# First expert mixture sorted by halves of the tokens, with part of its results combined beside the second half's experts

**Trace summary.** How to read it: one execution, slowest core, us unless ns; L and a number is a source line. 1 busy time by engine, 2 the same in 40 slices (tenths; PEclk the granted TensorE clock), 3 DMA queues, 4 the chain that set the end, 5 groups by cost and what they waited for, 6 DMA issues and landing times. The chain is left out here.

```text
span 1717.0 us, 26944 instructions
## 1 busy us (share of the span) xinstructions
PE 1259.3 (73%) x5977; PEld 894.7 (52%) x5978; DVE 837.3 (49%) x3407; ACT 766.2 (45%) x1922; POOL 612.5 (36%) x1055
## 2 busy tenths in 40 slices
PE   2444326398389999994578779999995994777775
PEld 1233215278268999994244434454442454666664
DVE  5777999675772222223367643444446336211111
ACT  3555526022284555542244445656555553523332
POOL 4666237000006656554566600000000000366675
PEclk9999756595599999997698889999997996688898
DMA  9200000003002222222111100000001332122221
GB/s 264 72 1 1 1 0 2 0 1 92 6 2 60 71 69 69 70 69 49 40 45 44 45 1 0 0 0 0 0 0 25 86 86 1 33 64 63 60 62 38
DMA packets 85698, 68.46 MB, mean 40 GB/s; under 512 B 18630, under 2 KB 74511, under 8 KB 85628
## 3 DMA queue, kind: packets, MB, share of 16 engines
q1 hardware_dynamic: 71228, 36.32, 8.7%
q0 software_dynamic: 14400, 31.39, 7.4%
HBM read 41.55 MB, written 26.64 MB: 40 GB/s over the span
## 5 line engine op out<-in xcount | busy, mean ns | idle before, releaser
L1432 POOL DMA_INDIRECT g_Z<-z,sitter x72 | 70.8, 983 | 543.5 <-SPq L1417 491.5
L1336 ACT ACTIVATE c_H<-ps,c_b 128x256 f32<-128x256 f32 x284 | 117.3, 470 | 132.9 <-PE ps L1365 132.0
L1280 POOL DMA_INDIRECT c_Z<-z,c_idx x142 | 138.5, 976 | 81.1 <-POOLq L1278 53.4
L1781 PE MATMUL ps<-BIG,w_ihT 128*128 x364 | 157.3, 581 | 5.2 <-ACTq L1794 5.2
L1569 POOL DMA_INDIRECT d_Y<-y,seat x128 | 130.4, 1019 | 77.6 <-issue 36.6
L1380 PE MATMUL ps<-w_dn,c_H 128*128 x1136 | 139.3, 276 | 2.1 <-issue 1.2
L1365 PE MATMUL ps<-c_ZT,c_w 128*128 128x256 f32 x568 | 136.4, 383 | 1.2 <-ACT c_ZT L1324 1.2
L1380 PEld LDWEIGHTS ps<-w_dn,c_H 128*128 128x128 f32 x1136 | 132.4, 192 | 4.2 <-issue 4.0
L1486 ACT ACTIVATE g_H<-ps,bias_cols 128x256 f32<-128x256 f32 x144 | 59.1, 471 | 133.0 <-PE ps L1523 92.2
L1781 PEld LDWEIGHTS ps<-BIG,w_ihT 128*128 128x128 f32 x364 | 70.2, 193 | 87.3 <-issue 87.3
L1462 DVE TENSOR_TENSOR g_ys<-ps,b_dn 128x128 f32<-128x128 f32 x72 | 17.6, 286 | 194.0 <-PE ps L1511 91.6
(11 more groups left out here) (498 smaller groups left out, 2765.2 us busy)
## 6 DMA issues: line engine op xcount, KB each, us to landing
y<-c_ys SPq DMA_DIRECT2D x71, 128.0 KB
z<-ZB SPq DMA_DIRECT2D x32, 256.0 KB, 2.7
z<-X SPq DMA_DIRECT2D x16, 256.0 KB, 4.2
c_Z<-z,c_idx POOLq DMA_INDIRECT x142
w_up<-in_L_ffn_W_dram SPq DMA_DIRECT2D x1, 2048.0 KB
w_dn<-in_L_ffn_W_dram SPq DMA_DIRECT2D x8, 256.0 KB
w_dn<-in_L_ffn_Wd_dram SPq DMA_DIRECT2D x8, 256.0 KB
d_Y<-y,seat POOLq DMA_INDIRECT x128
```

The source lines that it names most:

```text
L1280: pool.indirect_dma_start(Z[u][:, h, :], None, z, bass.IndirectOffsetOnAxis(ap=idx[h][u][:, 0:1], axis=0)).then_inc(fetched[u], 16)
L1336: act.activation(H[u][:, c, :], UP[u][c // 2][:, c % 2 * SLOT_TILE:(c % 2 + 1) * SLOT_TILE], ACT.Gelu, bias=(b1[u] if w_up is not None els ...
L1432: pool.indirect_dma_start(Z[t % DEPTH][h][:, :], None, z, bass.IndirectOffsetOnAxis(ap=k.sitter[:, t * HALVES + h:t * HALVES + h + 1], axis=0)
L1781: last = pe.matmul(view(k.ps[4 * u + j], wide, lanes), k.w_ihT[:, w, :], state(i, u, s, p, wide, lanes), start=True, stop=(s == 0))
```

**Timings so far.**

| what | value |
|---|---|
| time, median of 3 runs | 1719.53 us (1719.41 to 1723.33) |
| the profiled execution: time, span | 1718.78 us, 1717.0 us |
| busy over the span: PE, PEld, DVE, ACT, POOL | 73%, 52%, 49%, 45%, 36% |
| 650 to 700 us (`experts`): PE, PEld, DVE, ACT, POOL busy, granted clock, DMA | 50.00, 46.63, 12.79, 25.64, 29.83 of 50 us, 1.00, 70 GB/s |
| 860 to 900 us (`gnn1`): the same | 28.05, 16.38, 27.13, 19.32, 28.05 of 40 us, 0.96, 44 GB/s |
| 780 to 820 us (between them): the same | 16.89, 12.34, 13.38, 6.50, 19.30 of 40 us, 0.69, 46 GB/s |

**Task.**

```python
def _L0_ffn_ref(x, Wg, bg, W1, b1, W2, b2):      # x: 8192 tokens x 128, E = 8, hidden 512
    gate_logits = xf @ Wg + bg
    top_w, top_i = jax.lax.top_k(gate_logits, 2)
    top_w = softmax(top_w)
    w_dense = sum(one_hot(top_i, E) * top_w[..., None], axis=1)
    for e in range(E):
        h = gelu(xf @ W1[e] + b1[e])
        out = out + w_dense[:, e:e + 1] * (h @ W2[e] + b2[e])

def _L1_gnn_ref(x, adj, ...):                    # first part
    h = relu(einsum('ts,bsh->bth', adj, x @ Wg0 + bg0))
    h = relu(einsum('ts,bsh->bth', adj, h @ Wg1 + bg1))
    for p in range(1, 5):                        # windows of p tokens through an LSTM, zero state
        h at the last token of each window = _lstm_last(..., windows of p)

x = x + _L0_gnn_ref(layernorm(x), ...)
x = x + _L0_ffn_ref(layernorm(x), ...)
x = x + _L1_gnn_ref(layernorm(x), ...)
x = x + _L1_ffn_ref(layernorm(x), ...)
```

**Patch.**

- `route_shares` sorts the two halves of the tokens separately, each into a region of 72 tiles of 128 slots, padded to 128 instead of 256. There are now 72 tiles of 256 slots, and the two halves of a tile can have different experts.
- `experts_in` therefore does the first product and the gelu by 128 slots: 8 matmuls and 8 activations for a tile instead of 4 and 4. The first weights of both halves come by DMA from DRAM for each tile (twice 256 KB) instead of a VectorE copy from SBUF; the table in SBUF is gone. Rows are gathered ahead into a ring of 64 tiles of 128 in `BIG`, and VectorE copies each tile's pair out of it.
- From tile 44 on, VectorE also combines the results of the first half's tokens: three token tiles for each four expert tiles, 21 in all (`EARLY_TILES`), gathered by GpSimd from the first half's results once those are stored.
- `gnn1` gathers and combines the 43 tiles that remain, takes the normalization scale of five groups at its start and then mostly of two at once, normalizes two groups ahead on ScalarE, and signals each gate by itself.

```diff
-SLOTS0 = (2 * B * N + E * (SLOT_TILE - 1)) // SLOT_TILE * SLOT_TILE
+SHARES = 2
+SHARE = TILES // SHARES
+REGION = -(-((2 * SHARE * P + E * (P - 1)) // P * P) // SLOT_TILE) * SLOT_TILE // P
+SLOTS0 = SHARES * REGION * P
 SLOTS1 = -(-((B * N + E * (P - 1)) // P * P) // SLOT_TILE) * SLOT_TILE
...
+Z_RING, Z_SEMS = 64, 8
+Y_RING = 3
+LATE = 44
+EARLY_TILES = (SLOTS0 // SLOT_TILE - LATE) // 4 * Y_RING
...
+def route_shares(nc, k, sem):
...
+            dve.sem_inc(oh_used, DEEP)
+            for h in range(SHARES):
+                with dve.Fori(0, TURNS) as i:
+                    for b in range(DEEP):
+                        t, c = i * (DEEP // n) + (h * SHARE + b // n), b % n
+                        dve.wait_ge(oh_used, i * DEEP + (h * TURNS * DEEP + b + 1))
+                        dve.tensor_scalar(ohh[b][:, :], k.irow[:, h * REGION:(h + 1) * REGION], hi[c][:, ds(t, 1)],
+                                          k.token[:, ds(t, 1)], ALU.is_equal, ALU.mult).then_inc(oh_ready, 1)
...
+def paired(eng, step, first, stop, last):
+    for t in range(first):
+        step(t, t % 2, t // 2)
+    with eng.Fori(0, (stop - first) // 2) as i:
+        for j in range(first, first + 2):
+            step(i * 2 + j, j % 2, i + j // 2)
+    for t in range(stop, last + 1):
+        step(t, t % 2, t // 2)
+def experts_in(nc, k, sem, z, y, w_up):
+    staged, b_ready, b2_ready, turned, turned_sb, up, gelu, dn, y_ready, halfway, used = (
+        sem("c_" + n) for n in "staged b b2 turned turned_sb up gelu dn y halfway used".split())
+    z_in = [sem(f"c_z{b}") for b in range(Z_SEMS)]
+    y_in = [sem(f"c_y{b}") for b in range(Y_RING)]
+    w_in, stored = ([sem(f"c_{n}{u}") for u in range(2)] for n in ("w", "stored"))
+    TR, UP, Y = k.ps[0:2], [k.ps[2:4], k.ps[4:6]], k.ps[6:8]
+    HALVES = SLOT_TILE // P
+    NT, PER = SLOTS0 // SLOT_TILE, C * HALVES
+    FIRST, RING = NT // SHARES, Z_RING // HALVES
+    yt = [rows_of_tiles(of) for of in y]
+    with ExitStack() as own:
+        def mine(name, shape, count=2):
+            return [own.enter_context(nc.sbuf_tensor(f"c_{name}{u}", shape, F32)) for u in range(count)]
+        Z, ZT, ys, b2 = (mine(name, [P, SLOT_TILE]) for name in ("Z", "ZT", "ys", "b2_"))
         H = mine("H", [P, C, SLOT_TILE])
-        w1, b1 = mine("w1", [P, HID]), mine("b1", [P, C])
+        w1, b1 = ([mine(f"{name}_{u}_", [P, width]) for u in range(2)] for name, width in (("w1", HID), ("b1", C)))
+        rows = [mine(f"rows{b}_", [P, D]) for b in range(Y_RING)]
         block = own.enter_context(nc.Block())
+        def expert_of(eng, t, h):
+            return eng.value_load(k.expert[0:1, ds(t * HALVES + h, 1)], min_val=0, max_val=E - 1)
         @block.gpsimd
         def _(pool):
+            def fetch(n):
+                if n >= Z_RING:
+                    pool.wait_ge(staged, (n - Z_RING) // HALVES + 1)
+                if n >= Z_SEMS:
+                    pool.wait_ge(z_in[n % Z_SEMS], 16 * (n // Z_SEMS))
+                pool.indirect_dma_start(k.BIG[:, n % Z_RING * P:(n % Z_RING + 1) * P], None, z,
+                                        bass.IndirectOffsetOnAxis(ap=k.sitter[:, n:n + 1], axis=0)
+                                        ).then_inc(z_in[n % Z_SEMS], 16)
+            def fetch_result(m):
+                if m >= Y_RING:
+                    pool.wait_ge(used, m + 1 - Y_RING)
+                for c in range(2):
+                    pool.indirect_dma_start(rows[m % Y_RING][c][:, :], None, y[0],
+                                            bass.IndirectOffsetOnAxis(ap=k.seat[c][:, m:m + 1], axis=0)
+                                            ).then_inc(y_in[m % Y_RING], 16)
+            n, m, turn = Z_SEMS, 0, FIRST + 2
+            for b in range(n):
+                fetch(b)
+            for t in range(NT):
+                pool.wait_ge(staged, t + 1)
+                if t == turn:
+                    for u in range(2):
+                        pool.wait_ge(stored[u], 16 * (FIRST // 2))
+                rows_to = Z_SEMS + 13 * min(t + 1, turn) // 5 + 5 * max(t + 1 - turn, 0) // 4
+                while n < min(rows_to, NT * HALVES):
+                    fetch(n)
+                    n += 1
+                while m < min(3 * (t + 1 - turn) // 4, EARLY_TILES):
+                    fetch_result(m)
+                    m += 1
+        @block.sync
+        def _(sp):
+            def weights(t, u):
                 for h in range(HALVES):
+                    e = expert_of(sp, t, h)
+                    sp.dma_start(w1[u][h][:, :], w_up[ds(e, 1), :, :].rearrange("a d h -> (a d) h")).then_inc(w_in[u], 16)
+            def store(t, u, share):
+                sp.wait_ge(y_ready, t + 1)
+                sp.dma_start(yt[share][:, ds((t - share * FIRST) * HALVES, HALVES), :],
+                             ys[u][:, :].rearrange("p (h d) -> p h d", d=D)).then_inc(stored[u], 16)
+            def step(t, u, share):
+                if not (isinstance(t, int) and t > NT - 3):
+                    sp.wait_ge(up, t * PER + PER)
+                    weights(t + 2, u)
+                if not (isinstance(t, int) and t == 0):
+                    store(t - 1, 1 - u, share)
+            weights(0, 0)
+            weights(1, 1)
+            step(0, 0, 0)
+            step(1, 1, 0)
+            for share, first, stop in ((0, 2, FIRST), (1, FIRST + 1, NT - 3)):
+                with sp.Fori(0, (stop - first) // 2) as i:
+                    for j in range(first, first + 2):
+                        step(i * 2 + j, j % 2, share)
+                if share == 0:
+                    step(FIRST, FIRST % 2, 0)
+            for t in range(NT - 3, NT + 1):
+                step(t, t % 2, 1)
+            for u in range(2):
+                sp.wait_ge(stored[u], 16 * (NT // 2))
         @block.vector
         def _(dve):
+            dn_bias = k.b_dn0[:, :, :].rearrange("p e d -> p (e d)")
+            x_rows = k.X[:, :, :].rearrange("p t d -> p (t d)")
+            st_rows = k.st6[:, :, :].rearrange("p t n -> p (t n)")
+            def combine(m, b, turns):
+                dve.wait_ge(y_in[b], turns * 32)
+                for c, w in enumerate((k.W1, k.W2)):
+                    if c == 1:
+                        dve.wait_ge(halfway, m + 1)
+                    dve.scalar_tensor_tensor(out=x_rows[:, ds(m * D, D)], in0=rows[b][c][:, :], scalar=w[:, ds(m, 1)],
+                                             in1=x_rows[:, ds(m * D, D)], op0=ALU.mult, op1=ALU.add
+                                             ).then_inc((halfway, used)[c], 1)
+                dve.wait_ge(used, m + 1)
+                dve.bn_stats(st_rows[:, ds(m * 6, 6)], x_rows[:, ds(m * D, D)])
+            def step(s, j, r, ring):
+                known, u, v = isinstance(s, int), j % 2, 1 - j % 2
+                if not known or 1 <= s <= NT:
+                    es = [expert_of(dve, s - 1, h) for h in range(HALVES)]
+                    if not known or s >= 3:
+                        dve.wait_ge(gelu, (s - 2) * PER)
+                    for h in range(HALVES):
+                        last = dve.tensor_copy(b1[v][h][:, :], k.b_up0[:, ds(es[h] * C, C)])
+                    last.then_inc(b_ready, 1)
+                if not known or s < NT:
+                    for h in range(HALVES):
+                        dve.wait_ge(z_in[j * HALVES + h], (r + 1) * 16)
+                    if not known or s >= 2:
+                        dve.wait_ge(turned, s - 1)
+                    dve.tensor_copy(Z[u][:, :], k.BIG[:, ds((s - ring) * SLOT_TILE, SLOT_TILE)]).then_inc(staged, 1)
+                if not known or s >= 3:
+                    dve.wait_ge(dn, s - 2)
+                    dve.wait_ge(b2_ready, s - 2)
+                    if not known or s >= 5:
+                        dve.wait_ge(stored[v], r * 32 + (j - 3) // 2 * 16)
+                    dve.tensor_tensor(ys[v][:, :], Y[v][:, 0:SLOT_TILE], b2[v][:, :], ALU.add).then_inc(y_ready, 1)
+                if not known or 1 <= s <= NT:
+                    if not known or s >= 3:
+                        dve.wait_ge(y_ready, s - 2)
+                    for h in range(HALVES):
+                        last = dve.tensor_copy(b2[v][:, h * D:(h + 1) * D], dn_bias[:, ds(es[h] * D, D)])
+                    last.then_inc(b2_ready, 1)
+            for s in range(8):
+                step(s, s % 4, s // 4, 0)
+            for first, stop in ((8, RING), (RING, LATE), (LATE, 2 * RING), (2 * RING, NT)):
+                with dve.Fori(0, (stop - first) // 4) as i:
+                    for j in range(4):
+                        step(i * 4 + (first + j), j, i + first // 4, first // RING * RING)
+                        if first >= LATE and j > 0:
+                            combine(i * 3 + ((first - LATE) // 4 * 3 + (j - 1)), j - 1, i + ((first - LATE) // 4 + 1))
+            for s in range(NT, NT + 3):
+                step(s, s % 4, s // 4, 0)
         @block.scalar
...
             def step(t, u, r):
```

(155 more changed lines are left out.)

231 lines of the change are left out of this document (118 added, 113 removed).

**Outcome.** Change in run time: +7.1%.

The changed kernel takes 1844.83 us (median of 9 runs, 1836.23 to 1850.37) against 1719.69 us before (10 runs): a ratio of 1.071, with a 95% interval of 1.069 to 1.074. It is slower by 125 us. Its profiled execution took 1826.68 us (span 1824.9 us), against a span of 1717.0 us before, so the two traces hold 107.9 us of the difference. The other 17 us lie in no trace.

The account below looks back on a forecast made before the run. The prediction took TensorE as the experts' limit before and ScalarE's loop after, and a VectorE, ScalarE and gates chain in the graph layer. 30 us lost against about 49 saved gave roughly 19 gained: 1700 us, between 1662 and 1740; slower 0.27.

Parts of the forecast that it names:

- 30 us lost in the experts: Experts' loop: over 72 tiles the longer ScalarE loop takes 295 us instead of 265, 30 us lost.
- 49 us won in the graph layer: Graph layer: a group shrinks from 12.1 to 9 us, saving about 49 us over 16 groups.
- The early gathers and sums fit beside it on GpSimd and VectorE: Experts' loop: early gathers and sums of results run beside ScalarE's 4.1 us loop; no time was added for them.
- ScalarE's chain as the loop's limit: Experts' loop: 1.15 + 8 x 0.3 (gelus) + 0.38 (copy) + about 0.2 (signals), 4.1 us per tile.
- estimated 2.4: Experts' loop, ScalarE: the term 8 x 0.3 us, for eight gelus 128 wide in a tile.
- The weights' DMA, the fear named for the other side: Experts' loop: the weights' DMA comes late, one of two ways to a 4.8 us tile; no separate chance given.
- strongest way to the other side: Experts' loop: gelus nearly 0.4 us each or late weights; tile 4.8 us, 80 lost against 49 gained, about 1750 us.
- the estimated 9: Graph layer: us per group, from 12.1, by fewer sums, scales for two groups and normalization two groups ahead.

**Why the prediction was wrong.**

The forecast was 1700 us, a gain of 19 us: 30 us lost in the experts, 49 us won in the graph layer. Measured were 1844.83 us, a loss of 125 us.

**The main cause.** The change replaced gathers in pairs, with 1.5 us between pairs, by trains of up to eight gathers 0.30 us apart, and while a train runs, TensorE's signals (semaphore updates) to the other engines come late. In the steady parts of the experts' loop 211 of 541 recorded signals were over 0.4 us late, by up to 8.2 us; in the kernel before, 0 of 267. The loop depends on such a signal at three places (product to gelus, transposes to copy, second product to sum), so a tile went from 3.8 to 5.6 us, and the experts from 279.3 to 418.5 us. With the changed kernel's row gathers issued in pairs and nothing else changed, the tile of the loop's first part (tiles 4 to 36) went from 5.63 to 4.39 us and the late signals from 117 of 286 to 19 of 272. Gathers per tile fell only from 2.6 to 2, and the loss for each of them, over an undisturbed tile of 3.9 us, from 0.66 to 0.25 us. With the early results left out besides, the experts took 339.1 us and the kernel 1764.62 us. Pairs do not take the whole delay away: in that kernel a tile takes 4.4 us beside them, and 3.9 where no gathers are left.

**"The early gathers and sums fit beside it on GpSimd and VectorE" is the step that failed.** By busy time they fit: GpSimd is busy for 176 of 419 us there, VectorE for 121. What counted was how closely the gathers follow each other. The prediction treated an engine off the path as free; here what it issues decided when another engine's signals arrive. The row gathers alone, without any early result, already cost 1.24 us per tile, since they are fetched ahead by 13 for 5 tiles instead of 2 for each. That step of the change, the fetching ahead, stands nowhere in the prediction.

The price of trains could have been read in the trace before. Its second mixture issues two gathers and two scatters by turns, also by indirect DMA, four to eight of them with pauses of 0.3 to 0.6 us: 67 of TensorE's 162 recorded signals between 1500 and 1695 us are late there, by up to 3.9 us, and none of VectorE's or ScalarE's. At the start of the graph layer 32 gathers follow each other from 794.6 to 834.3 us, and the signal of a matmul (line 1731) that ended at 821.70 is recorded at 837.67, 16.0 us late; the sum that needs it starts at 837.77. VectorE's small dependent steps come every 1.4 us in the second half of this train; in its first half, ahead of TensorE's first matmul there (812.11), the same steps came every 0.2 us:

```profile
808.36 0.17 DVE L1540 TENSOR_TENSOR d_root<-rstd,d_half 128x4 f32<-128x4 f32 x1
808.57 0.16 DVE L1541 TENSOR_TENSOR d_root<-d_root,rstd 128x4 f32<-128x4 f32 x1
...
834.20 0.16 DVE L1540 TENSOR_TENSOR d_root<-rstd,d_half 128x4 f32<-128x4 f32 x1 [1.25 <-DVE rstd L1542]
835.59 0.16 DVE L1541 TENSOR_TENSOR d_root<-d_root,rstd 128x4 f32<-128x4 f32 x1 [1.23 <-DVE d_root L1540]
...
837.69 0.16 DVE L1604 SCALAR_TENSOR_TENSOR mean<-gm,rstd 128x4 f32<-128x4 f32 x1 [0.54 <-DVE rstd L1542]
837.77 0.68 DVE L1612 TENSOR_TENSOR d_O<-ps,b_g1b 128x512 f32<-128x512 f32 x1
```

The change moved such trains into the loop that TensorE's signals pace.

**ScalarE's chain as the loop's limit, estimated at 4.1 us per tile: not borne out.** The forecast put 30 us on it. Eight gelus take 2.17 us (estimated 2.4), the copy 0.40 to 0.43. In the kernel with pairs and no early results, behind the last gather, none of TensorE's 52 recorded signals is late. There the copy ends 3.6 us after the first product began, a tile takes 3.9 us (four tiles from 843.96 to 859.52), and TensorE is busy for all of 15.50 us at a granted clock of 1.00; the next product (847.92) follows the end of the second product (846.04 + 2.05):

```profile
843.96 1.98 PE L1638 MATMUL ps<-c_ZT,c_w 128*128 128x128 f32 x16
...
846.04 2.05 PE L1622 MATMUL ps<-w_dn,c_H 128*128 x16
...
847.09 0.43 ACT L1584 ACTIVATE c_ZT<-ps 128x256 f32<-128x256 f32 x1
...
847.92 2.05 PE L1638 MATMUL ps<-c_ZT,c_w 128*128 128x128 f32 x16
```

So TensorE stays the limit of the undisturbed loop, and the split costs about 0.1 us per tile over the 3.8 of before, not 0.4. The 4.4 us of this kernel's steady loop, near the estimate of 4.1, go with the signals that pairs still delay (56 of 517 late).

**The weights' DMA, the fear named for the other side: a small part.** With the loads taken away, the changed kernel was 27 us shorter; with the loads added, the kernel before was 11 us longer (one run). The prediction's strongest way to the other side was a tile of 4.8 us from late weights or slow gelus, with 1750 us in all: the right place, but a cause that is not the main one, and still 95 us short.

**The graph layer, estimated at 49 us saved: it saved 41 us, but mostly elsewhere than forecast, so the near total is luck.** The forecast had each of 16 groups shrink from 12.1 to 9 us. From the first second-layer bias add to the last, a group took 12.2 us in the mean before and 11.3 after, which saves 13 us in all. Another 26 us were saved ahead of the first of these bias adds (46.1 us after the start of the stage before, 20.3 now), where the forecast had nothing, and 2 us behind the last. Undisturbed groups do take 8.0 us, less than the estimated 9, but a few gaps, of 35.9, 19.7 and 16.3 us, took most of that back; in the longest, signals were up to 26.8 us late during the first 36 gathers.

**The route was left out of the sum, and its list loop cost 10.8 us.** It now multiplies 72 columns at once instead of 142, and took 54.9 instead of 44.1 us. TensorE is shown busy for 55.00 of 55 us at a granted clock of 0.50, its lower level of 1.2 GHz; in the kernel before the clock stood at 0.50 ahead of the loop too, and rose to 0.93 in the mean within it. Whether the narrower matmuls are why it stayed down was not tried. Another 2.7 us lie ahead of the loop; what they are stays open.

The traced sum is 2.7 + 10.8 + 139.2 - 41 - 4 = 107.7 us; the stages behind the graph layer give the 4. Of the 139.2 us of the experts, 15.9 are lost in the first four tiles (the loop opens with a train of 15 gathers, and its first two tiles take 13.2 and 8.9 us), and 123 in the other 68.

**What to carry to other kernels.**

Look at how indirect gathers are spaced, not only at how busy GpSimd is. Beside a loop paced by TensorE's signals, pairs with 1.5 us of other work between them left none of these signals late in the kernel before; in the changed loop pairs cost about 0.5 us per tile, and trains of up to eight about 1.7. Before moving gathers under another stage, look in the trace for a place where they already follow each other closely, and read there what the other engines wait for: a wait on TensorE that ends long after its matmul did, so that the profile names no releaser ("remote"), is the mark. When a prefetch is restructured, keep the old spacing as long as the old rate of fetching is enough.

**What the runs showed of the hardware.**

- While GpSimd's indirect gathers follow each other with pauses of 0.3 to 0.6 us, what TensorE signals reaches the other engines late: some of it singly within a train, and most of the rest soon after the train's last gather ended, from 1.3 and 1.6 us on in two stretches of the experts and 2.3 us on in the graph layer (there one signal came 5.8 us after). TensorE itself went on: it started its next matmuls within the trains. Signals of VectorE and ScalarE were not late in the experts' loop. The Trainium skill, Perfetto Trace Analysis, Tensor Engine Instruction (MATMUL, LD_WEIGHTS), says that the end shown for a matmul is an estimate, and that the semaphore is updated only after PSUM has acknowledged the writes. The trace agrees that the two can lie apart, by up to 8.2 us in the steady loop. Whether the acknowledgement or the signal is held, and what it shares with the gathers, no run here shows.
- The length of a train alone does not set the delay. In the graph layer of the kernel before, gathers come in trains of eight from 840 to 990 us, and 17 of TensorE's 56 recorded signals are late there, but by 1.5 us at most, where trains of up to eight in the experts' loop gave up to 8.2 us. In the train of 32 ahead of them, with the same pauses of 0.30 us throughout, VectorE's 22 signals up to 817 us were on time, and from 818 us on, after TensorE had begun its matmuls at 812.11, 17 of 20 up to 840 us were late, by up to 2.5 us. What else it takes was not tried.
- The Trainium skill, SBUF — State Buffer, Who interferes with whom, has only VectorE and GpSimd in each other's way, by a port that they share. Here 176 of the 186 gathers in the experts took 0.94 to 0.95 us beside VectorE's copies, and the engine whose results came late was TensorE, so that rule does not account for this wait.
- With 512 KB of weights per tile on their way, some control instructions took 0.70 us instead of 0.02 to 0.07: 94 in the loop of the changed kernel, 5 without the loads, none in the kernel before, 36 in the kernel before with such loads added. The effect is small beside the other: it is part of the 27 us that came back without the loads.
